# Recurrence: the reset gate's product split in two, biases by TensorE, a PSUM bank for each gate

**Trace summary.** The page is one execution under the profiler, slowest core; times in us unless marked ns, Lnnn a source line. Parts: engine busy times, 40 slices in busy tenths (PEclk is TensorE's granted clock), DMA queues, the critical chain, the costliest instruction groups (busy, mean ns, idle before and its releaser), DMA issues. The chain is left out here.

```text
span 3671.1 us, 62677 instructions
## 1 busy us (share of the span) xinstructions
PE 2715.6 (74%) x17586; PEld 2286.2 (62%) x17586; DVE 2049.3 (56%) x7215; ACT 1396.5 (38%) x4053; POOL 944.3 (26%) x917
## 2 busy tenths in 40 slices
PE   1853999164697499999998479945522998967877
PEld 1753989154597477777776479934421775436777
DVE  3665455344636767777667624444467774326633
ACT  1521767010296423333222156625631332314433
POOL 0106744300353100000000376353322442012100
PEclk9975999576599789999999589977766997978899
DMA  5121444101334132223320234321100111000034
GB/s 187 57 90 48 139 114 116 55 0 37 94 104 119 32 111 89 103 101 104 110 93 33 76 107 114 96 67 46 40 7 18 63 63 73 0 14 0 0 99 133
DMA packets 243660, 271.09 MB, mean 74 GB/s; under 512 B 41816, under 2 KB 193884, under 8 KB 243420
## 3 DMA queue, kind: packets, MB, share of 16 engines
q1 hardware_dynamic: 221660, 222.01, 19.3%
q0 software_dynamic: 21760, 46.18, 4.2%
HBM read 183.16 MB, written 81.27 MB: 72 GB/s over the span
## 5 line engine op out<-in xcount | busy, mean ns | idle before, releaser
L1469 PE MATMUL _scan_ps_reset_candidate<-x,ident 128*128 128x256 f32 x1024 | 353.9, 429 | 0.0
L648 ACT ACTIVATE top_hidden<-top_ps_up,top_b_up 128x128 f32<-128x128 f32 x960 | 274.9, 369 | 103.4 <-PE top_ps_up L577 97.4
L504 POOL IOTA top_expert_number_int<- 128x8 int32 x2 | 0.3, 138 | 1036.4 <-POOLq L84 1036.4
L577 PE MATMUL top_ps_up<-top_rows_t,top_w_up_here 128*128 128x128 f32 x1920 | 258.3, 278 | 1.4 <-ACT top_rows_t L631 0.6
L585 PE MATMUL top_ps_out<-top_w_down,top_hidden 128*128 x1920 | 254.3, 276 | 0.9 <-DVE top_out L784 0.9
L526 POOL DMA_INDIRECT top_rows_back<-sorted_out,top_slot x192 | 188.9, 984 | 218.4 <-DMA sorted_out<-top_out 138.0
L577 PEld LDWEIGHTS top_ps_up<-top_rows_t,top_w_up_here 128*128 128x128 f32 x1920 | 237.4, 195 | 2.9 <-ACT top_rows_t L631 2.6
L585 PEld LDWEIGHTS top_ps_out<-top_w_down,top_hidden 128*128 128x128 f32 x1920 | 234.4, 193 | 1.4 <-issue 1.4
L784 DVE TENSOR_TENSOR top_out<-top_ps_out,top_b_down 128x128 f32<-128x128 f32 x240 | 69.5, 290 | 241.7 <-PE top_ps_out L585 241.5
L577 PE MATMUL glu_ps_up<-glu_rows_t,glu_w_up_here 128*128 128x128 f32 x1408 | 189.2, 278 | 7.3 <-DVE glu_hidden L774 6.7
L1574 ACT ACTIVATE recur_scan_reset<-_scan_ps_reset_candidate,recur_scan_bias 128x32 f32<-128x32 f32 x256 | 73.6, 288 | 317.9 <-PE _scan_ps_reset_candidate L1469 317.9
(11 more groups left out here) (463 smaller groups left out, 7100.3 us busy)
## 6 DMA issues: line engine op xcount, KB each, us to landing
recur_adj_adj<-adj_band_scaled SPq DMA_DIRECT2D x32, 896.0 KB, 4.6
slice_weights<-make_sw SPq DMA_DIRECT2D x32, 512.0 KB, 2.6
spread_sw<-slice_weights SPq DMA_DIRECT2D x32, 512.0 KB, 3.6
recur_scan_push_adj<-in_push_adj SPq DMA_DIRECT2D x62, 256.0 KB
top_rows<-sorted_in SPq DMA_DIRECT2D x120, 128.0 KB
sorted_out<-top_out SPq DMA_DIRECT2D x120, 128.0 KB
recur_adj_adj<-in_far_adj SPq DMA_DIRECT2D x28, 512.0 KB, 3.9
sorted_in<-table_zeros SPq DMA_DIRECT2D x20, 576.0 KB
```

Of the source, the lines that this page charges most:

```text
L577: last = nc.tensor.matmul(ps_u[n % 2][:, c * P:(c + 1) * P], w_here[n % 2][:, c * P:(c + 1) * P], g_t[n % 2][:], start=True, stop=True)
L648: last = nc.scalar.activation(hid[n % 3][:, c * P:(c + 1) * P], ps_u[n % 2][:, c * P:(c + 1) * P], ACT.Relu, bias=bu[:, bass.ds(expert[n] ...
L1469: return nc.tensor.matmul(out, lhs, rhs, start=start, stop=stop, skip_group_check=True)
```

**Old kernel.**

- time, median of 3: 3676.68 us (3673.35 to 3678.91)
- profiled execution, its own time: 3672.65 us
- its span: 3671.1 us
- busy: TensorE / weight loads / VectorE / ScalarE: 2715.6 / 2286.2 / 2049.3 / 1396.5 us
- first and last reset sigmoid of the recurrence start at: 1290.3 and 1996.0 us
- filler products in the recurrence: 1024 passes, 353.9 us busy
- granted clock, 1290 to 1300, 1300 to 1400, 1400 to 1990 us: 0.50, 0.92, 1.00
- TensorE idle before the recurrence's first product, waiting for the loads: 8.44 us

**Reference program.**

```python
def step(h, i):
    x = jnp.take(h_e, i, axis=1)
    row = jnp.take(norm_adjT, i, axis=1)
    x_par = jnp.einsum('bj,bjd->bd', row, h)
    iou = x @ W_ioux.T + b_ioux + x_par @ W_iouh.T + b_iouh
    r, z = jnp.split(iou, 2, axis=1)
    r, z = (jax.nn.sigmoid(r), jax.nn.sigmoid(z))
    hc = jnp.tanh(x @ W_coux.T + b_coux + x_par * r @ W_couh.T + b_couh)
    h_new = z * x_par + (1.0 - z) * hc
    h = jax.lax.dynamic_update_slice(h, h_new[:, None, :], (0, i, 0))
    return (h, None)
```

**Patch.** Each gate has a PSUM bank of its own. The reset product of the next node is split: wh times `offset` at the end of a step, and minus wh times `near` once the newest term is known. The biases are no longer given to ScalarE but added by a product of one row with ones. The own parts of a group are started at other places, one filler product of two in each step is left out (both in the first step of a group), and 14 fillers run ahead of the wait for the weights.

```diff
+WARM_UP = 14
...
-        bias = st.sb("bias", [P, 2, 3])
+        minus_wr = st.sb("minus_w_reset", [P, P])
+        bias = st.sb("bias", [1, 2, 3 * P])
...
-        rc_banks = [st.ps(f"ps_reset_candidate{p}", [P, 512]) for p in range(2)]
-        ps_rc = [bank[:, 0:2 * P].rearrange("p (g h u c) -> p g h u c", h=2, u=GROUP_NODES, c=LANES) for bank in rc_banks]
-        idle_rc = [bank[:, 2 * P:4 * P] for bank in rc_banks]
+        r_bank, c_bank = st.ps("ps_reset", [P, 512]), st.ps("ps_candidate", [P, 512])
+        ps_r, ps_c = [bank[:, 0:P].rearrange("p (h u c) -> p h u c", h=2, c=LANES) for bank in (r_bank, c_bank)]
+        idle_c = c_bank[:, 2 * P:4 * P]
...
+        offset_ready, near_ready = st.sem("offset_ready"), st.sem("near_ready")
...
-                with nc.allow_non_contiguous_dma("six columns of bias"):
-                    sp.dma_start(bias[:, 0, 0:2], col(b_ioux, 2)).then_inc(loaded, 16)
-                    sp.dma_start(bias[:, 1, 0:2], col(b_iouh, 2)).then_inc(loaded, 16)
-                    sp.dma_start(bias[:, 0, 2:3], col(b_coux, 1)).then_inc(loaded, 16)
-                    sp.dma_start(bias[:, 1, 2:3], col(b_couh, 1)).then_inc(loaded, 16)
+                for k, (gates, cand_bias) in enumerate(((b_ioux, b_coux), (b_iouh, b_couh))):
+                    sp.dma_start(bias[:, k, 0:2 * P], row(gates)).then_inc(loaded, 16)
+                    sp.dma_start(bias[:, k, 2 * P:3 * P], row(cand_bias)).then_inc(loaded, 16)
...
                 def own_part(g, gate):
                     rhs = y_t[:, :, g * GROUP_NODES:(g + 1) * GROUP_NODES, :]
-                    if gate == 1:
-                        mm(ps_z, wx[:, 1, :], rhs, start=True)
-                    else:
-                        mm(ps_rc[g % 2][:, gate // 2, :, :, :], wx[:, gate, :], rhs, start=gate == 0)
+                    mm((ps_r, ps_z, ps_c)[gate], wx[:, gate, :], rhs, start=True)
+
+                def bias_part(gate):
+                    mm((ps_r, ps_z, ps_c)[gate], bias[0:1, 0, gate * P:(gate + 1) * P], core.ones[0:1, :])
...
-                def fill(g, first=False):
-
-                    mm(idle_rc[(g + 1) % 2], core.ident[:], core.x[:, 0:2, :], start=first)
-
+                def fill(first=False):
+
+                    mm(idle_c, core.ident[:], core.x[:, 0:2, :], start=first)
+
+                for k in range(WARM_UP):
+                    fill(k == 0)
                 pe.wait_ge(loaded, 128)
                 for gate in range(3):
                     own_part(0, gate)
+                pe.wait_ge(b_ready, 1)
+                for gate in range(3):
+                    bias_part(gate)
                 for t in range(N):
                     g, u = divmod(t, GROUP_NODES)
                     k, q = divmod(g, BLOCK_GROUPS)
                     s = g - 1
-                    part = ps_rc[g % 2]
+                    sums = base[:, :, t, :]
                     if t:
+                        pe.wait_ge(near_ready, t)
+                        mm(ps_r[:, :, u, :], minus_wr[:], near[:]).then_inc(r_ps, 1)
                         pe.wait_ge(node_sum, t)
-                    sums = base[:, :, t, :]
-                    mm(part[:, 0, :, u, :], wh[:, 0, :], sums).then_inc(r_ps, 1)
+                    else:
+                        mm(ps_r[:, :, u, :], wh[:, 0, :], sums).then_inc(r_ps, 1)
                     mm(ps_z[:, :, u, :], wh[:, 1, :], sums).then_inc(z_ps, 1)
                     if u == 0 and s >= 0:
+                        own_part(g, 2)
+                        bias_part(2)
                         transpose_rows(s)
+                    else:
+                        fill()
                     for ks, quad in far_steps[t, 0]:
                         far_quad(ks, k + 1, quad, ks == k)
-                    fill(g, t == 0)
                     pe.wait_ge(xr_ready, t + 1)
-                    mm(part[:, 1, :, u, :], wh[:, 2, :], xr[:]).then_inc(cand_ps, 1)
-                    fill(g)
+                    mm(ps_c[:, :, u, :], wh[:, 2, :], xr[:]).then_inc(cand_ps, 1)
                     if u == 3 and first_taken <= g + 1 < GROUPS_ALL:
                         pe.wait_ge(arrived_taken, g)
                     for ks, quad in far_steps[t, 1]:
@@ -1554,28 +1566,29 @@
                         push_rows(s - 1, 1, True).then_inc(pushed_rest, 1)
                     if u == 1 and s in PUSHING:
                         push_near(s)
-                    if u == 2 and g + 1 < GROUPS_ALL:
-                        own_part(g + 1, 0)
-                        own_part(g + 1, 2)
                     if u == 3 and s in PUSHING_FAR:
                         push_rows(s, 0, True)
                     if u == 3 and g + 1 < GROUPS_ALL:
+                        own_part(g + 1, 0)
+                        bias_part(0)
                         pe.wait_ge(z_ready, t + 1)
                         own_part(g + 1, 1)
+                        bias_part(1)
+                    if t + 1 < N:
+                        pe.wait_ge(offset_ready, t + 1)
+                        mm(ps_r[:, :, (t + 1) % GROUP_NODES, :], wh[:, 0, :], offset[:])
 
             @block.scalar
...
-                    a(r[:], part[:, 0, :, u, :], ACT.Sigmoid, bias=bias[:, 0, 0:1]).then_inc(r_ready, 1)
+                    a(r[:], ps_r[:, :, u, :], ACT.Sigmoid).then_inc(r_ready, 1)
                     act.wait_ge(z_ps, t + 1)
-                    a(z[t % 2][:], ps_z[:, :, u, :], ACT.Sigmoid, bias=bias[:, 0, 1:2]).then_inc(z_ready, 1)
+                    a(z[t % 2][:], ps_z[:, :, u, :], ACT.Sigmoid).then_inc(z_ready, 1)
                     act.wait_ge(cand_ps, t + 1)
-                    a(cand[:], part[:, 1, :, u, :], ACT.Tanh, bias=bias[:, 0, 2:3]).then_inc(cand_ready, 1)
+                    a(cand[:], ps_c[:, :, u, :], ACT.Tanh).then_inc(cand_ready, 1)
...
+                v.tensor_scalar(minus_wr[:], wh[:, 0, :], -1.0, None, ALU.mult)
...
-                        mine.mark(v.tensor_tensor(offset[:], base[:, :, t + 1, :], near[:], ALU.add))
+                        v.tensor_tensor(offset[:], base[:, :, t + 1, :], near[:], ALU.add).then_inc(offset_ready, 1)
...
+                        dve.wait_ge(offset_ready, t + 1)
                     dve.wait_ge(cand_ready, t + 1)
                     if reach:
-                        mine.mark(v.tensor_tensor(near[:], minus_slope[:], cand[:], ALU.mult))
-                        near_done = mine.k
+                        v.tensor_tensor(near[:], minus_slope[:], cand[:], ALU.mult).then_inc(near_ready, 1)
                     mine.mark(v.scalar_tensor_tensor(minus_fresh[:], update, 1.0, cand[:], ALU.subtract, ALU.mult))
                     fresh_done = mine.k
                     if reach:
-                        dve.wait_ge(own, near_done)
+                        dve.wait_ge(near_ready, t + 1)
                         v.tensor_tensor(base[:, :, t + 1, :], offset[:], near[:], ALU.subtract).then_inc(node_sum, 1)
```

More of the change, by code:

```diff
@@ L1403, in _ @@
             def _(sp):
-                col = lambda a, n: a.rearrange("(n p) -> p n", p=P)
+                row = lambda a: a.rearrange("(a n) -> a n", a=1)
                 wide = lambda a, n: a.rearrange("r f -> (r f)").rearrange("(a n) -> a n", a=1).to_broadcast([P, n])
@@ L1568, in _ @@
                 a = nc.scalar.activation
-                act.wait_ge(b_ready, 1)
                 for t in range(N):
                     g, u = divmod(t, GROUP_NODES)
-                    part = ps_rc[g % 2]
                     act.wait_ge(r_ps, t + 1)
-                    a(r[:], part[:, 0, :, u, :], ACT.Sigmoid, bias=bias[:, 0, 0:1]).then_inc(r_ready, 1)
+                    a(r[:], ps_r[:, :, u, :], ACT.Sigmoid).then_inc(r_ready, 1)
                     act.wait_ge(z_ps, t + 1)
-                    a(z[t % 2][:], ps_z[:, :, u, :], ACT.Sigmoid, bias=bias[:, 0, 1:2]).then_inc(z_ready, 1)
+                    a(z[t % 2][:], ps_z[:, :, u, :], ACT.Sigmoid).then_inc(z_ready, 1)
                     act.wait_ge(cand_ps, t + 1)
-                    a(cand[:], part[:, 1, :, u, :], ACT.Tanh, bias=bias[:, 0, 2:3]).then_inc(cand_ready, 1)
+                    a(cand[:], ps_c[:, :, u, :], ACT.Tanh).then_inc(cand_ready, 1)
                     if u == 0 and g:
```

**Outcome.** Slower: a run takes 14.0% more time than it did.

The changed kernel takes 4186.02 us (median of 4, 4183.97 to 4194.07) beside 3677.35 us of the kernel before, a ratio of 1.1396 with a 95% interval from 1.1371 to 1.1421. It is slower by 509 us, far outside the forecast range of 3618 to 3690 us.

The account below looks back on a forecast made before the run. The prediction took the recurrence's chain of small dependent operations as the bound, with TensorE late in fourth steps. A 22 us gain over 64 groups and about 3 us from the warm-up led to 3652 us, range 3618 to 3690.

Parts of the forecast that it names:

- the strongest way to end slower: Recurrence's light stretches: one filler fewer lowers the granted clock, 0.4 us on 150 steps, about 3715 us; slower had chance 0.15.
- The chain: Dependent operations of each recurrence step: last reset product waits for the term, not the sum; 0.23 us off, 59 us over 255 steps.
- The crowded steps: Fourth step of a fully loaded group, TensorE late: 0.88 us of products added, a 0.51 us filler removed, 0.37 us lost net.
- The first step: First step of a group in the recurrence: about 0.2 us expected to remain as gain from the shorter chain.
- The forecast gain of 22 us: Whole recurrence: 40 fully loaded groups gaining about 0.2 us each and 24 lighter ones some 0.6 us, counts estimated.
- The warm-up: Fillers in TensorE's 8.4 us wait for weights: may avoid a granted clock of 0.50 from 1290 to 1300 us, about 3 us.

**Why the prediction was wrong.**

**The main cause.** The change takes filler products off TensorE, from two in each step to one and none in a group's first step, and puts bias products and a split reset product in their place. The granted clock then falls to 0.50, the lower of TensorE's two levels (1.2 GHz), in the second step, and stays there for the recurrence, where it was 1.00 (2.4 GHz) before. A step takes 4.80 us in place of 2.77 us, the program 4186.02 us in place of 3677.35 us. That the clock is a cause and not a companion is shown by adding work only: with two fillers in every step and two more at each group's border the changed kernel ran at 1.00 and took 3860.75 us (one run), 325 us less than 4186.02 us. With one filler taken out of the kernel before and nothing else, the clock was 0.50 to 0.75 by stretches and the time 3849.3 us (one run), 172 us more.

**The step that failed.** The forecast was 3652 us. It put the falling clock down as the strongest way to end slower, but kept it out of the sum, and where it priced it, let it act on 150 steps at 0.4 us a step, 3715 us. The runs show the low clock on nearly all 256 steps, and at a price of at least 1.27 us a step (325 us over 256). No working stood behind the 0.4 us; it is about what two short products on the chain lose, whose starts are 0.22 us apart at full clock and 0.43 us at half. Even in a step with little to do the loss is twice that: the second step of the kernel before, at 0.50, took 3.24 us, its shortest steps at 1.00 took about 2.42 us. In a crowded step the products off the chain became the chain: an own or bias product followed the last by 0.72 us. In the kernel before, TensorE was busy for 199.6 of the 200 us from 1400 to 1600 us, and in the changed one for 198.5: the busy share gave no warning.

**The chain, as forecast.** The prediction said that letting the last reset product wait for the newest term, not for the full sum, takes 0.23 us off a step. In the changed kernel the sum still starts 0.23 us behind the term, now beside the chain. The third step of the third group has little to do beside the chain. At full clock it took 2.42 us in the kernel before, 2.22 us with the split and the banks, both fillers and the biases left at ScalarE, and 2.04 us in the changed kernel with more filler. So the split gives 0.20 us in a step that nothing else limits, close to the forecast 0.23 us. The other 0.18 us are the two functions in the chain: without a bias operand they took 198 ns and not 288 ns each. The prediction had missed this gain. The Trainium skill, page "ScalarE: Activation LUTs", section "What ACT_TABLE_LOAD costs", states that a bias given as a pointer to one value a partition adds about 93 ns; the trace agrees, with 90 ns.

**The crowded steps, right in direction, too small.** The prediction put a loss of 0.37 us into a group's fourth step: four added products at 0.22 us each, less one filler of 0.51 us. With the split and both fillers but no bias products the clock was 1.00 from 1300 us on. Only two of the four products are added there and no filler is taken away, 0.44 us by the same prices; the mean fourth step became 0.55 us longer. A bias product costs far more than 0.22 us. At full clock the stretch from a group's own reset product to the product with `offset` took 0.55 us without the two bias products (1604.31 to 1604.86) and 1.67 us with them (2345.91 to 2347.58, in the changed kernel with its second filler back), 0.56 us for each. From these figures the fourth step's loss at full clock is 0.55 + 1.12 - 0.51, about 1.2 us (an estimate).

The first step was forecast to gain 0.2 us, and with the split and both fillers its mean became 0.44 us longer. The change moves the candidate's own product there, ahead of the candidate product, and the sum counted neither this product and its bias product nor the two fillers that the change leaves out there. The second step lost 0.15 us and the third gained 0.22 us. The recurrence took 764.6 us against 705.7 us and the program 3728.91 us, a ratio of 1.0158 with an interval from 1.0055 to 1.0261. With the bias products alone and both fillers a step took 3.04 us against 2.78 us once the clock was 1.00. The forecast gain of 22 us was thus not to be had with both fillers kept.

**How the loss divides.** Only bounds can be given, as the clock and the work act together. The changed kernel with more filler is at 3861 us: 325 us of the 509 us are the least that the low clock costs, as that run has more to do. The other 184 us are the most that the added work costs at full clock, as the filler that run added is in them too. At the low clock, taking the bias products out of the changed kernel saved 172 us (4013.83 us, one run).

**The warm-up.** The prediction gave the 14 fillers ahead of the weights 3 us. They did keep the clock at 1.00 to about 1291 us. With 1 in place of 14 the kernel took 4192.12 us in a single run, which lies within the spread of the changed kernel (4183.97 to 4194.07 us), so no gain is shown.

**What tips the clock** is partly open. Thinner filler is enough to lose the clock for most of the time in the kernel before. In the changed kernel it is not all: putting the second filler back alone gave 4233.89 us at a clock between 0.50 and 0.84 from 1300 us on; half of it 4266.12 us; and without the bias products and with its thin filler the changed kernel stayed at 0.50 but for a short stretch. With both fillers, the split alone ran at 1.00 from 1300 us on, and the bias products alone from near 1400 us on. In the run with the second filler back, the clock fell where a group's border left push, own, bias and short products and row transposes without a filler from 2344.63 to 2349.69 us. Fillers at that border and in a group's first step were added together, so which of them counts was not tried apart.

**What to carry to other kernels.**

A filler product can be what holds the clock, and is then no slack: before one is traded for useful short products, check the granted clock of the stretch, and price every product of the stretch at half speed, since those off the chain can become the chain. A single step at full clock (2.02 us here) shows what a shorter chain could give, and the crowded stretches at a group's border show what TensorE will allow. A kernel's own low stretch prices the low clock before any change is made: here the kernel before had steps of 2.85 to 4.01 us at 0.50 from 1290 to 1312 us. When several parts go in together, run each alone: here the split with its banks, the bias products, and one filler less cost 61, 107 and 172 us alone beside the kernel before on the same chip, and the whole change 509 us.

**What the runs showed of the hardware.**

- TensorE had next to no idle time between products and still ran at half speed for nearly all of the 1222.9 us of the recurrence: 198.51 us busy in 200 us at 0.50. The Trainium skill, "TensorE: Matmul & The Clock Gate", under "What's actually happening", says that the clock is set by how busy the engine has been. Busy time in the profile's sense did not separate the levels here (198.92 us in 200 us at 1.00 with more filler); the two runs differ in their mix of products.
- The same code can sit at either level: the kernel before with the bias products alone ran at about 0.50 to near 1400 us and at 1.00 for the rest, and the changed kernel with its second filler back swung between 0.50 and 0.84.
- A 32-bit product of one row with 128 columns costs TensorE as much as one of 128 rows where the two kinds alternate: 0.72 us to the next start at the low clock, 0.42 us at the full one. Two such one-row products made the stretch around them longer by 1.88 us at the low clock and 1.12 us at the full one.
- A sigmoid or tanh of 128x32 took 198 ns without and 288 ns with a bias operand.
